# A fused mixing and feed-forward kernel: start-up with four row gathers instead of eight, and its weight preparation reordered

### Which function is being tuned?

```python
w = cond_weights[conditions]                 # (128, 32, 32)
y = einsum('bct,bcd->bdt', x, w)             # x: (128, 32, 256)
def bitlinear(x, w):
    s = 127 / clip(max|x| over the row, 1e-5)
    xq = clip(round(x * s), -128, 127) / s
    u = 1 / clip(mean|w|, 1e-5)
    wq = clip(round(w * u), -1, 1) / u
    return xq @ wq.T
out = x + bitlinear(gelu(bitlinear(y, w1)), w2)   # w1: (1024, 256), w2: (256, 1024)
```

### What does the change do?

Only the work before the loop is touched. The row gathers fall from eight to four (`DIRECT` 2 to 1): they serve quad 0, and quad 1's matrices are read back from DRAM like later ones, after a first store of that quad's part. The conditions are loaded by ScalarE's queue, broadcast to all partitions, and turned into row numbers by VectorE alone; SyncE no longer waits between the loads of `w2`. The clip of the rounded weights moves behind the transposes: `unturned` subtracts the offset and takes the minimum with 1 on the way out of PSUM, and a second pass in SBUF takes the maximum with -1. `w2` is rounded in two halves by GpSimd, and both halves leave PSUM through VectorE. The orders on TensorE, VectorE and ScalarE change with it. Declarations are left out of the diff.

```diff
--- before.py
+++ after.py
@@ -54,9 +54,10 @@
...
     HALF = 512
-    DIRECT = 2
+    DIRECT = 1
+    PICK = SPT * DIRECT * QUAD + 1
     RING = 4
-    WARM_UP = 7, 5, 6
+    WARM_UP = 8, 3, 2
...
@@ -213,29 +215,28 @@
...
+            def store_mix(first, end):
+                sp.wait_ge(samples_in, 16)
+                return sp.dma_start(mix_dram.rearrange("b c d -> b (c d)")[first:end, :], mix_samples[first:end, :])
...
-            for n, landed in enumerate((w1_in_a, w1_in_b, x_first, None)):
-                if landed is not None:
-                    sp.wait_ge(landed, 16)
-                k, part = n // 2, n % 2
-                sp.dma_start(w2_tiles[:, k, part * HALF:(part + 1) * HALF],
-                             w2_rows[:, k, part * HALF:(part + 1) * HALF]).then_inc(w2_quarter[n], 16)
+            sp.dma_start(w2_tiles[:, 0, :], w2_rows[:, 0, :]).then_inc(w2_in_a, 16)
+            sp.dma_start(w2_tiles[:, 1, :], w2_rows[:, 1, :]).then_inc(w2_in_b, 16)
             load_x(2, QUAD - 2).then_inc(x_in, 16)
...
             load_x(QUAD, QUAD).then_inc(x_in, 16)
-            sp.wait_ge(samples_in, 16)
-            sp.dma_start(mix_dram.rearrange("b c d -> b (c d)"), mix_samples[:, :]).then_inc(mix_stored, 16)
+            store_mix(QUAD * SPT, 2 * QUAD * SPT).then_inc(quad1_stored, 16)
+            store_mix(2 * QUAD * SPT, B).then_inc(mix_stored, 16)
+            sp.wait_ge(quad1_stored, 16)
+            load_mix(1, 1)
             sp.wait_ge(x_in, 32)
...
@@ -264,25 +265,19 @@
...
         def _(pool):
...
             pool.wait_ge(w2_scale_ready, 1)
-            nc.gpsimd.tensor_scalar(w2_mag[:, :], w2_in[:, :], w2_scale[:, :], MAGIC,
-                                    ALU.mult, ALU.add).then_inc(w2_rounded, 1)
+            for n in range(2):
+                at = slice(n * H, n * H + H)
+                nc.gpsimd.tensor_scalar(w2_mag[:, at], w2_in[:, at], w2_scale[:, :], MAGIC,
+                                        ALU.mult, ALU.add).then_inc(w2_mag_ready, 1)
@@ -339,10 +336,13 @@
...
                 if isinstance(quad, int):
-                    pe.wait_ge(mix_ready_dve, pair + 1)
-                    pe.wait_ge(mix_ready_act, pair + 1)
+                    if quad == 0:
+                        pe.wait_ge(mix_ready_dve, pair + 1)
+                        pe.wait_ge(mix_ready_act, pair + 1)
+                    else:
+                        pe.wait_ge(mix_in[1], 16 * SPT)
                 else:
-                    pe.wait_ge(mix_in[parity], 8 * SPT * (quad - parity))
+                    pe.wait_ge(mix_in[parity], 8 * SPT * (quad + parity))
                 if not isinstance(pair, int) or pair >= 1:
...
@@ -413,32 +413,30 @@
...
+            pe.wait_ge(zeros_ready, 1)
+            warm_up(WARM_UP[0])
             pe.wait_ge(consts, SPT + 3)
-            pe.wait_ge(zeros_ready, 1)
-            pe.wait_ge(cond_ready, 1)
-            nc.tensor.matmul(o_ps[:, 0:DIRECT * QUAD], sample_sel[:, :], cond_f[:, :],
-                             start=True, stop=True).then_inc(rows_ps, 1)
-            warm_up(WARM_UP[0])
+            pe.wait_ge(w1_part_dve, 1)
+            total(w1_sum_at, w1_part[:, 0:2], True, False)
+            warm_up(WARM_UP[1])
             pe.wait_ge(w1_part_dve, 2)
             pe.wait_ge(w1_part_act, 1)
-            total(gt_ps[:, 0:6].bitcast(F32), w1_part).then_inc(w1_sum_ps, 1)
-            warm_up(WARM_UP[1])
+            total(w1_sum_at, w1_part[:, 2:4], False, True).then_inc(w1_sum_ps, 1)
             mix_pair(0, 0, 0)
...
             for n in range(2):
-                pe.wait_ge(w1_mag_ready, n + 1)
+                pe.wait_ge((w1_mag_dve, w1_mag_act)[n], 1)
                 bank = h_ps[0][:, n * HALF:(n + 1) * HALF].bitcast(F16)
...
@@ -451,28 +449,29 @@
...
+            pe.wait_ge(w1_ready, 2)
+            up(0, 0, 0)
             pe.wait_ge(w2_part_act, 2)
-            total(gt_ps[:, 6:10].bitcast(F32), w2_part).then_inc(w2_sum_ps, 1)
-            pe.wait_ge(w1_ready, 2)
-            up(0, 0, 0)
+            total(w2_sum_at, w2_part[:, 0:2], True, True).then_inc(w2_sum_ps, 1)
             up(1, 1, 0)
-            stage1(1, 1, 0)
+            turn_pair(1, 1)
             up(2, 2, 1)
-            pe.wait_ge(w2_mag_ready, 1)
             for n, bank in enumerate((gt_ps[:, :], o_ps[:, :].bitcast(F16))):
-                for k in range(per_bank):
-                    for c in range(DK):
-                        at = c * H + (n * per_bank + k) * P
-                        ins = nc.tensor.transpose(bank[:, k * D + c * P:k * D + (c + 1) * P],
-                                                  halves(w2_mag[:, at:at + P]), ident[:, :])
+                pe.wait_ge(w2_mag_ready, n + 1)
+                for k in range(HK):
+                    at = n * H + k * P
+                    ins = nc.tensor.transpose(bank[:, k * P:(k + 1) * P],
+                                              halves(w2_mag[:, at:at + P]), ident[:, :])
                 ins.then_inc(w2_t_ps, 1)
             up(3, 3, 1)
+            pe.wait_ge(w2_low_done, 2)
+            turn(0, 0)
+            mix_pair(1, 1, 0)
+            turn(1, 1)
+            turn_pair(2, 0)
+            mix_pair(1, 1, 1)
             pe.wait_ge(w2_ready, 2)
-            turn(0, 0)
-            stage1(1, 1, 1)
-            turn(1, 1)
             with pe.Fori(0, QUADS // 2 - 1) as i:
...
+            def unturned(w_low, bank):
+                return nc.vector.tensor_scalar(w_low, bank, -HALF_OFFSET, 1.0, ALU.add, ALU.min)
...
@@ -581,10 +583,6 @@
...
-            def clip(w_mag):
-                return nc.vector.tensor_scalar(w_mag, w_mag, MAGIC + 1.0, MAGIC - 1.0, ALU.min, ALU.max)
...
@@ -612,70 +610,68 @@
...
                 nc.vector.memset(place[:, :], 0.0).then_inc(zeros_ready, 1)
...
+            dve.wait_ge(cond_in, 32)
+            clamp_conditions()
+            dve.wait_ge(consts, SPT)
+            for j in range(SPT):
+                picked = cond_f[C * j:C * j + C, 0:PICK - 1].rearrange("c (t j) -> c t j", j=SPT)[:, :, j]
+                nc.vector.tensor_scalar(row_of[C * j:C * j + C, :], picked, float(C), channel[C * j:C * j + C, :],
+                                        ALU.mult, ALU.add).then_inc(rows_ready, 1)
+            nc.vector.tensor_copy(cond_col[:, :], cond_f[:, PICK - 1:PICK]).then_inc(cond_col_ready, 1)
...
+            spread(0, range(0, SPT // 2))
             nc.vector.tensor_scalar(w1_mag[:, 0:w_half], w1_in[:, 0:w_half], w1_scale[:, :], MAGIC,
-                                    ALU.mult, ALU.add).then_inc(w1_rounded_dve, 1)
-            spread(0, range(0, SPT // 2))
-            dve.wait_ge(w1_rounded_dve, 1)
-            clip(w1_mag[:, 0:w_half]).then_inc(w1_mag_ready, 1)
+                                    ALU.mult, ALU.add).then_inc(w1_mag_dve, 1)
             nc.vector.tensor_scalar(w1_unit[:, :], w1_mean[:, :], INV_QMAX, None, ALU.mult).then_inc(unit_ready, 1)
-            dve.wait_ge(w1_rounded_act, 1)
-            clip(w1_mag[:, w_half:]).then_inc(w1_mag_ready, 1)
-            dve.wait_ge(cond_col_in, 16)
-            clamp_conditions(cond_col[:, :], cond_col_i[:, :], cond_col_wrap[:, :],
-                             cond_col_f[:, :]).then_inc(cond_col_ready, 1)
...
             pair_step(0, 0)
-            pair_h_scale(0)
             pair_inv(0, 0)
             for n in range(2):
+                at = slice(n * HALF, n * HALF + HALF)
                 dve.wait_ge(w1_t_ps, n + 1)
-                nc.vector.tensor_scalar(w1_t[:, :, n * HALF:(n + 1) * HALF], w1_bank(n), -HALF_OFFSET, None,
-                                        ALU.add).then_inc(w1_ready, 1)
+                unturned(w1_low[:, :, at], w1_bank(n)).then_inc(w1_low_done, 1)
                 if n == 0:
-                    spread(1, range(0, SPT // 2))
-            copy_pair(0, 0)
+                    pair_h_scale(0)
+                else:
+                    copy_pair(0, 0)
+                dve.wait_ge(w1_low_done, n + 1)
+                nc.vector.tensor_scalar(w1_t[:, :, at], w1_low[:, :, at], -1.0, None, ALU.max).then_inc(w1_ready, 1)
+            spread(1, range(0, SPT // 2))
             pair_max(1, 1)
             pair_step(1, 1)
+            pair_inv(1, 1)
             pair_h_scale(1)
-            pair_inv(1, 1)
             dve.wait_ge(w2_sum_ps, 1)
-            weight_scale(gt_ps[:, 6:10].bitcast(F32), w2_mean, w2_scale, w2_scale_ready)
+            weight_scale(w2_sum_at, w2_mean, w2_scale, w2_scale_ready)
             nc.vector.tensor_scalar(w2_unit[:, :], w2_mean[:, :], INV_QMAX, None, ALU.mult).then_inc(unit_ready, 1)
-            spread(2, range(0, SPT // 2))
-            spread(3, range(0, SPT // 2))
-            dve.wait_ge(unit_ready, 2)
...
             copy_pair(1, 1)
+            dve.wait_ge(unit_ready, 2)
             tile_scales(0, 0)
-            dve.wait_ge(w2_rounded, 1)
-            clip(w2_mag[:, :]).then_inc(w2_mag_ready, 1)
+            for n, bank in enumerate((gt_ps[:, :], o_ps[:, :].bitcast(F16))):
```

(139 more changed lines are left out.)

### Where does the old version spend its time?

The page is one execution under the profiler, slowest core; times in us unless marked ns, Lnnn a source line. Parts: engine busy times, 40 slices in busy tenths (PEclk is TensorE's granted clock), DMA queues, the critical chain, the costliest instruction groups (busy, mean ns, idle before and its releaser), DMA issues.

```text
span 112.0 us, 2778 instructions
## 1 busy us (share of the span) xinstructions
PE 100.5 (90%) x824; PEld 71.6 (64%) x824; DVE 97.5 (87%) x277; ACT 83.7 (75%) x113; POOL 49.0 (44%) x55
## 2 busy tenths in 40 slices
PE   0878994678999999999999999999999997999990
PEld 0423761346776777777777777787868685767860
DVE  5369789999889999898989898989898989999781
ACT  4028579188898897979797888888797979799810
POOL 6568767244524352616171717171616162534300
PEclk9999999999999999999999999999999999999999
DMA  1998355764402631353135305430202020202025
GB/s 22 310 285 284 85 186 187 212 185 110 111 0 83 200 100 19 107 180 101 20 104 177 105 12 120 161 105 12 94 0 94 0 94 0 94 6 97 0 94 187
DMA packets 14427, 12.15 MB, mean 108 GB/s; under 512 B 4308, under 2 KB 13652, under 8 KB 14420
## 3 DMA queue, kind: packets, MB, share of 16 engines
q1 hardware_dynamic: 14020, 11.41, 33.4%
q0 software_dynamic: 400, 0.66, 2.0%
HBM read 7.34 MB, written 4.72 MB: 108 GB/s over the span
## 4 chain that ended last, share of the span: by engine, by line
PE 71%; DVE 11%; issue 5%; DMA 4%; ACT 4%; POOL 1%; SPq 1%; ACTq 0%; POOLq 0%
PE o_ps L399 20%; PE h_ps L362 20%; PE y_ps L351 12%; PE gt_ps L383 12%; DMA w_in<-in_w 4%; DVE g_max L530 3%; PE yt_ps L329 3%; PE h_ps L399 2%; DVE y_max L506 1%; PE h_ps L422 1%; DVE mix L582 1%; ACT g L722 1%; POOL g_mag L307 1%; DVE w_mag L587 1%; PE h_ps L445 1%
## 5 line engine op out<-in xcount | busy, mean ns | idle before, releaser
L307 POOL TENSOR_SCALAR g_mag<-g,g_inv 128x1024 f32<-128x1024 f32 x31 | 35.5, 1145 | 50.1 <-DVE g_inv L548 50.1
L530 DVE TENSOR_REDUCE g_max<-g 128x1 f32<-128x1024 f32 x32 | 38.8, 1212 | 2.7 <-ACT g L722 2.5
L722 ACT ACTIVATE g<-h_ps,h_scale 128x1024 f32<-128x1024 f32 x32 | 35.8, 1120 | 3.0 <-PE h_ps L362 3.0
L729 ACT ACTIVATE g_t<-gt_ps 128x1024 bf16<-128x1024 f16 x30 | 30.8, 1027 | 9.5 <-PE gt_ps L383 9.5
L362 PE MATMUL h_ps<-w_t,y_t 128*128 128x512 bf16 x128 | 32.7, 379 | 0.8 <-DVE y_t L525 0.8
L399 PE MATMUL o_ps<-w_t,g_t 128*128 128x256 bf16 x224 | 29.0, 273 | 0.1
L399 PEld LDWEIGHTS o_ps<-w_t,g_t 128*128 128x128 bf16 x224 | 21.8, 98 | 8.8 <-issue 0.5
L383 PE MATMUL gt_ps<-ident,g_mag 128*128 128x128 f16 x248 | 18.9, 219 | 0.8 <-POOL g_mag L307 0.4
L383 PEld LDWEIGHTS gt_ps<-ident,g_mag 128*128 128x128 f16 x248 | 16.2, 98 | 4.1 <-POOL g_mag L307 0.8
L351 PE MATMUL y_ps<-x_all,mix 128*128 (+1 forms) x64 | 17.9, 403 | 0.4 <-ACT mix L743 0.4
L362 PEld LDWEIGHTS h_ps<-w_t,y_t 128*128 128x128 bf16 x128 | 11.2, 98 | 9.0 <-DVE y_t L525 1.2
(11 more groups left out here) (67 smaller groups left out, 64.8 us busy)
## 6 DMA issues: line engine op xcount, KB each, us to landing
out<-x_all SPq DMA_DIRECT2D x15, 256.0 KB, 2.2
x_all<-in_x SPq DMA_DIRECT2D x7, 512.0 KB
w_in<-in_w SPq DMA_DIRECT2D x2, 512.0 KB, 4.4
w_in<-in_w SPq DMA_DIRECT2D x4, 256.0 KB, 3.0
x_all<-in_x SPq DMA_DIRECT2D x2, 256.0 KB, 5.2
mix_dram<-mix_samples SPq DMA_DIRECT2D x1, 512.0 KB, 3.1
mix<-mix_dram SPq DMA_DIRECT2D x24, 16.0 KB, 1.8
out<-x_all SPq DMA_DIRECT2D x2, 128.0 KB, 1.9
```

The lines of the kernel that those rows point to most:

```text
L307: nc.gpsimd.tensor_scalar(g_mag[:, k, :], g[:, k, :], g_inv[:, k:k + 1], MAGIC, ALU.mult, ALU.add).then_inc(g_mag_ready, 1)
L530: nc.vector.tensor_reduce(g_max[:, k:k + 1], g[:, k, :], AX.X, ALU.max, apply_absolute_value=True).then_inc(g_max_done, 1)
L722: nc.scalar.activation(g[:, k, :], h_ps[k % 2][:, :], ACT.Gelu_apprx_tanh, scale=h_scale[:, k:k + 1]).then_inc(g_ready, 1)
L729: nc.scalar.activation(g_t[:, k, :], turned[:, :], ACT.Copy, bias=-HALF_OFFSET).then_inc(g_t_ready, 1)
```

### How fast was the old version?

| what | before |
|---|---|
| median time (3 runs) | 114.64 us |
| span of the profiled execution | 112.0 us (the page gives its span; the launches beside it took 114.35 to 114.87) |
| TensorE (PE) busy | 100.5 us, 90% |
| VectorE (DVE) busy | 97.5 us, 87% |
| ScalarE (ACT) busy | 83.7 us, 75% |
| GpSimd (POOL) busy | 49.0 us, 44% |
| granted TensorE clock, mean | 1.000 of full speed (2.4 GHz) |
| chain that ended last | PE 71%, DVE 11%, issue 5%, DMA 4%, ACT 4% |
| TENSOR_REDUCE `g_max`, L530 | 32 times, 1212 ns each |
| MATMUL `y_ps`, L351 | 64 records, 17.9 us |

### What was expected?

VectorE's order was taken to bound the start, TensorE the loop: second weight out at 25.3 us plus 4.8 us in series starts the loop at 30.1, 2.1 us later than 28.04, giving 116.7 us, range 114.8 to 118.2.

### Faster or slower?

Run time went up by 5.3%.

| | before | after |
|---|---|---|
| median | 114.69 us (114.35 to 114.87) | 120.74 us (120.46 to 120.80) |
| ratio | | 1.053, 95% interval 1.050 to 1.056 |
| span of the profiled execution | 112.0 us | 119.0 us (that execution took 120.77 us) |

What follows compares the result with a forecast made beforehand.

Steps and rivals of the forecast that it cites:

- the late mixing of pair 2: Before the loop: pair 2 is mixed only once the second weight leaves PSUM; before, its maximum was taken at 22.67 us.
- The loop moves as a whole, by what its start moves: TensorE's loop is unchanged and gapless from about 28 us, so the time moves as `up` of tile 4 does, 2.1 us.
- The start up to the first mixing is left where it was: Loads, gathers and first mixing: the forecast gave the new condition loads no delay and counted only VectorE's passes from there.
- the gathers and the first weight might come sooner: Other side: work up to the second weight 3 us forward, loop at 27 us, 113.7 us; faster by over 0.5%: 0.16.
- The spread of pair 1 is later, and it is won back: VectorE spreads pair 1 behind both first-weight halves: `up` of tile 0 1.4 us later, then lighter VectorE work recovers it.
- The second weight is out at about 25.3 us: Before the loop: the second weight's second half leaves PSUM at about 25.3 us; before, the two copies ended near 24.9.
- Pair 2 in series behind it, 4.8 us: Behind 25.3 us, `turn` of tile 0 through mixing of pair 3 run serially, 4.8 us, so `up` of tile 4 starts at 30.1.

### Why was the prediction wrong?

The main cause of the measured 6.05 us, and the one that the forecast had left out, is the start: VectorE waits for two loads that put the conditions on all 128 partitions, and these land beside the first weight and the first x. It reads them at 8.04 us instead of 2.37, the first gather goes out at 9.95 instead of 4.42, and the first mixing starts 3.8 us later. With the old 4-partition load and selection matmul put back the kernel took 118.33 us, against 120.74. The second cause is the late mixing of pair 2, which the forecast had: moving it back gave 2.7 us (119.21 to 116.50) with the conditions loaded ahead of the weights, and 2.2 us (118.33 to 116.15) with the old row numbers. Both undone leave 116.15 us, 1.5 us above the kernel before.

- **The loop moves as a whole, by what its start moves: right within 0.4 us.** `up` of tile 4 starts 6.6 us later, the span ends 7.0 later, and the launches took 6.05 us more.
- **The start up to the first mixing is left where it was: this step failed.** The prediction put the spread of pair 1 at 15.5, its mixing at 16.0 and `up` of tile 0 at 17.05 us. They came at 20.12, 20.60 and 21.54, each about 4.5 late, and 3.8 of that is the first mixing at 14.41 instead of 10.61. It had priced the passes of VectorE but gave the loads of the conditions no term at all. The same two loads landed in 2.4 and 2.7 us when the weights were held back, and in 5.7 and 6.7 beside them. The later of the two, at 8.02 us, is a column that only the gather of whole samples needs; the first was there at about 6.5. By the Trainium skill, page "DMA: Bandwidth & Descriptors", section "Issuing engines are not separate DMA queues", loads started by any engine run on the same 16 DMA engines and interleave. This case agrees: loading from ScalarE's queue kept nothing apart.
- **The wide loads cost the first weight time too.** The prediction weighed only that the gathers and the first weight might come sooner. Its second half landed at 8.57 us instead of 6.65. And VectorE, which takes its work in order, reads the conditions before it sums that weight: the weight's scale came at 13.64 us instead of 8.68, in the same moment as the second gather (13.67). So with the scale where it was, an earlier gather would not have brought the first mixing forward.
- **Not every small load is caught.** The old load of 32 words on 4 partitions, issued from ScalarE's queue beside the same weights, landed at 2.51 us, and that kernel took 114.15 us. The same page of the Trainium skill, in "Why a DMA increments its semaphore by 16 and not by 1", has a transfer over 128 partitions run on 16 engines and, by the same rule, one over 4 on 4 at most, complete when the last has finished. The landing times fit this, and so does the count of packets on ScalarE's queue: 36 for the old load, which is 32 words and 4 more, and 288 for the two wide ones, which is twice the sum of 128 and 16. No run here shows the engines of a load one by one, nor which counts more, the partitions, the packets or the bytes.
- **The failed term was not a simple delay.** Undoing it gave back 2.4 us, not 3.8, because the gathers then meet the large loads: the second took 5.41 us to land when issued at 5.77, and 2.27 us in the changed kernel at 11.40. A late start hides a second wait. Pacing the second weight as before did not mend it while the conditions stood on 128 partitions: 119.41 against 119.21 with the conditions loaded ahead of the weights, 121.96 as the only thing undone.
- **The spread of pair 1 is later, and it is won back: right, but too small.** From pair 0 to pair 1 the kernel loses 2.24 us, where 1.4 were forecast, and by `up` of tile 2 it has won back 2.05. The pass in SBUF, estimated at 0.35 us, took 0.42. On the chain between the two pairs the mixing of pair 0 and the transposes of the first weight took 2.05 and 1.71 us instead of 1.58 and 0.89, and the forecast had no term for that.
- **The second weight is out at about 25.3 us: right but for the start.** It came at 29.69, 4.4 us late, 3.8 of them from the failed step.
- **Pair 2 in series behind it, 4.8 us: right.** It took 4.9 us (29.75 to 34.68), and 2.4 us with pair 2 in its old place.

What stays open is the last 1.5 us. With the old row numbers and pair 2 early the first mixing still starts at 12.07 us instead of 10.61, as the second gather takes 5.56 us to land; the old row numbers and the pacing together, which would show whether the pacing frees the early gathers, were not tried. In that kernel TensorE also stands still for 0.88 us ahead of the mixing of pair 2, whose matrices now come from DRAM; the halving of the gathers, which brought this, was not undone in any run. TensorE's half-rate products around the first mixing (below) were not isolated either.

### What carries over to other kernels?

Price the landing of every small load whose result starts a chain, not only its bytes: beside 1.25 MB or more of weights and x, 8 KB over 128 partitions took 5.7 us, and eight words on each of 4 partitions took 1.7. When a wait at the head of a chain is removed, look at what the next transfer will then fly beside, before counting the whole gain. And work that ends in a serial chain (mix, maximum, round, transpose) is worth starting in any idle gap ahead of the last weight, even where it looks harmless later.

### What did the runs show of the hardware?

Wide small loads and a large load slowed each other. With two loads onto 128 partitions, 8.5 KB together, beside it, the second half of the first weight took 7.3 us to land instead of 4.95, the DMA engines were busy 56% of the time from 2 to 5 us and moved 136 GB/s; with a load of 32 words on 4 partitions in their place they were busy 94% and moved 277 GB/s.

Starting the zero products early did not bring TensorE to full rate for the first mixing. In the changed kernel eight products of 512 columns ran from 1.25 to 4.85 us, TensorE then waited 6.26 us, three more began at 11.53, and the mixing of pair 0 took 2.05 us and the 16 transposes behind it 1.71 on the chain; before, they took 1.58 and 0.89. What sets this is not shown. The kernel before with only its small load moved to ScalarE's queue runs the same products, and there the mixing took 1.10 us although TensorE had waited 1.41 us ahead of it; its last five zero products had run at full rate (1.24 us for five), where in the kernel before they took 2.29. The weight loads of the early products start 0.43 us apart, before and after, which is 512 columns at 1.2 GHz, although the row PEclk shows full speed there. In the kernel with the old row numbers the mixing, from 11.92 us on, took 2.04 us as well, and there the record does show the lower level. The busy times by stretch, for 8 to 14 us, of that kernel and then of the changed one:

```profile
8.00:14.00 6.00, 2.36 (x9) 1.76 (x10) 1.94 (x9) 2.69 (x5) 1.73 (x2) 0.67 0.57 199
```
```profile
8.00:14.00 6.00, 2.08 (x7) 1.38 (x7) 3.90 (x14) 0.97 (x3) 3.13 (x4) 1.00 0.63 238
```

The columns are the stretch, its length, the busy time and count of PE, PEld, DVE, ACT and POOL, the granted clock, the DMA share and GB/s. In the changed kernel this stretch holds three zero products that took 1.44 us together, 0.48 each, where at full rate five took 1.24, 0.25 each. A granted clock of 1.00 beside products at half rate is not to be trusted alone; the durations decide.
